# Ranking stage of a four-layer graph kernel: the block test moves from VectorE to ScalarE and GpSimd, and the compared row becomes 16-bit

### What is the reference?

```python
edge_index = jnp.stack([src, dst])
h = jnp.maximum(_layernorm(x, axis=-1), 0.0)
x = x + _L0_gnn_ref(h, edge_index, edge_attr_32, ...)   # three attention layers over the edges
h = jnp.maximum(_layernorm(x, axis=-1), 0.0)
x = x + _L1_gnn_ref(h, edge_index, ...)                 # degree-normalised messages
h = jnp.maximum(_layernorm(x, axis=-1), 0.0)
x = x + _L2_gnn_ref(h, src, dst, edge_weight)           # three hops of weighted sums
h = jnp.maximum(_layernorm(x, axis=-1), 0.0)
x = x + _L3_gnn_ref(h, edge_index, ...)                 # eight gated matmuls per node
```

### What does the change do?

VectorE no longer writes `pbi`. In its place ScalarE computes, for each key, the distance from the middle of the partition's block, `away = |key / 512 - p - 511/1024|`, in 32-bit floats (98x125, one ACTIVATE with the function Abs), and GpSimd asks whether that is below 0.5, which holds for the keys of block p and no others. The bias `-(p + 511/1024)` is written once, into `mid`, by VectorE. ScalarE's two ACTIVATEs of tile n stand in its program ahead of the copies of tile n, and wait for `down` of tile n-2, the last reader of their buffer. Apart from that, `K.iota` has 16-bit integers in place of 32-bit floats; only L285 and L287 read it.

```diff
-F32, I32, BF16 = mybir.dt.float32, mybir.dt.int32, mybir.dt.bfloat16
+F32, I32, BF16, I16 = mybir.dt.float32, mybir.dt.int32, mybir.dt.bfloat16, mybir.dt.int16
...
-        pbi = {(k, b): s.sb(f"pbi_{k}{b}", [K.NP, P], I32) for k in KEYS for b in (0, 1)}
+        mid = s.sb("mid", [K.NP, 1])
+        away = {(k, b): s.sb(f"away_{k}{b}", [K.NP, P]) for k in KEYS for b in (0, 1)}
...
         @block.scalar
         def _(act):
+            act.wait_ge(s.s_mid, 1)
+            act.wait_ge(K.s_keys0, 32)
             for c in peeled(act, K.NCH):
+                if again(c):
+                    act.wait_ge(K.s_keys1, 32)
                 for t in range(T):
                     n = c * T + t
+                    for k in KEYS:
+
+                        if again(c) or t > 1:
+                            act.wait_ge(s.by_name[f"down_{k}"], n - 1)
+                        nc.scalar.activation(away[k, t % 2][:], keyb[k][0:K.NP, bass.ds(n * P, P)], ACT.Abs,
+                                             bias=mid[:], scale=1.0 / LO).then_inc(s.by_name[f"part_{k}"], 1)
                     for k in KEYS:
                         act.wait_ge(s.by_name[f"counted_{k}"], n + 1)
...
             nc.vector.memset(zb[:], 0.0).then_inc(s.s_zero, 1)
+            nc.vector.tensor_scalar(mid[:], K.part[0:K.NP, :], -1.0, -(LO - 1) / (2.0 * LO), ALU.mult,
+                                    ALU.add).then_inc(s.s_mid, 1)
...
                 n, b = c * T + t, t % 2
-                if again(c) or t > 1:
-                    v.wait_ge(s.by_name[f"down_{k}"], n - 1)
-                nc.vector.tensor_scalar(pbi[k, b][:], keyb[k][0:K.NP, bass.ds(n * P, P)], 9, None,
-                                        ALU.arith_shift_right).then_inc(s.by_name[f"part_{k}"], 1)
-
                 v.wait_ge(s.by_name[f"counted_{k}"], c * T + max(t, 1))
...
-                        nc.gpsimd.tensor_scalar(ohpt[k, b][:], pbi[k, b][:], K.part[0:K.NP, :], None,
-                                                ALU.is_equal).then_inc(s.by_name[f"down_{k}"], 1)
+                        nc.gpsimd.tensor_scalar(ohpt[k, b][:], away[k, b][:], 0.5, None,
+                                                ALU.is_lt).then_inc(s.by_name[f"down_{k}"], 1)
...
-            K.iota, K.part = sb(c1, "iota", [D, LO]), sb(c1, "part", [D, 1])
+            K.iota, K.part = sb(c1, "iota", [D, LO], I16), sb(c1, "part", [D, 1])
```

More of the change, by code:

```diff
@@ L189, in ranks @@
 def ranks(nc, K, a):
-    with phase(nc, "rank", ["s_cast", "s_tp", "s_zero"]
+    with phase(nc, "rank", ["s_cast", "s_tp", "s_zero", "s_mid"]
                + [f"{n}_{k}" for n in ("part", "down", "along", "copied", "looked", "counted", "dotted") for k in KEYS]
```

### What does the profiler show before the change?

One profiled execution on the slowest core, in us unless ns is written; L12 is line 12 of the kernel. 1 busy time (PEld: TensorE's weight loads), 2 busy tenths in 40 slices (PEclk: granted clock), 3 DMA queues, 4 the chain that ended last, 5 costly groups with the idle time before them and its releaser, 6 DMA issues. The chain is left out here.

```text
span 5220.0 us, 59933 instructions
## 1 busy us (share of the span) xinstructions
PE 3146.5 (60%) x11618; PEld 1736.6 (33%) x11618; DVE 3434.8 (66%) x11144; ACT 2266.7 (43%) x5188; POOL 2288.7 (44%) x1913
## 2 busy tenths in 40 slices
PE   4776777773766584861214533332322389999998
PEld 1223444450444242441113412222322233333333
DVE  6995666663766686875455533445445378888888
ACT  2335877873554252543541210002323255555554
POOL 3556766712663452524314447777888800000000
PEclk9998999985787796985556655555555599999999
DMA  2003444432332131216649923443333322222221
GB/s 108 0 0 78 119 113 113 117 104 57 84 86 66 40 62 31 60 44 134 167 112 192 218 49 77 79 79 82 81 79 80 74 77 81 77 79 81 75 81 62
DMA packets 663013, 443.52 MB, mean 85 GB/s; under 512 B 280210, under 2 KB 589695, under 8 KB 662403
## 3 DMA queue, kind: packets, MB, share of 16 engines
q1 hardware_dynamic: 388376, 261.22, 18.1%
q0 software_dynamic: 128000, 96.21, 9.8%
q10 hardware_dynamic: 146381, 83.38, 5.7%
HBM read 233.67 MB, written 210.61 MB: 85 GB/s over the span
## 5 line engine op out<-in xcount | busy, mean ns | idle before, releaser
L1964 PE MATMUL last_ps_z<-k_w,last_at 128*128 128x512 f32 x1568 | 746.8, 609 | 0.0
L2058 DVE SCALAR_TENSOR_TENSOR last_res<-last_zc,last_gate,last_res 128x128 f32<-128x128 f32 (+1 forms) x1960 | 558.2, 346 | 41.9 <-issue 1.3
L608 POOL DMA_INDIRECT gat_g<-gat_out,gat_rec x200 | 252.3, 1261 | 399.8 <-DMA gat_rec<-records_d 314.1
L1964 PEld LDWEIGHTS last_ps_z<-k_w,last_at 128*128 128x128 f32 x1568 | 275.2, 190 | 319.8 <-issue 319.8
L608 POOL DMA_INDIRECT gat_g<-in_x,gat_rec x200 | 254.0, 1270 | 267.5 <-issue 244.6
L2019 ACT ACTIVATE last_zc<-last_ps_z 128x768 f32<-128x768 f32 x392 | 319.8, 816 | 63.1 <-PE last_ps_z L1964 44.9
L1227 POOL DMA_INDIRECT hop_g<-hop,hop_rec x200 | 251.5, 1258 | 91.3 <-issue 57.3
L1352 POOL DMA_INDIRECT gate_g<-hops_sum,gate_rec x200 | 244.2, 1221 | 76.2 <-issue 60.4
L1340 POOL DMA_INDIRECT node_rows<-gate_row,gate_rec x200 | 250.2, 1251 | 61.0 <-issue 60.4
L1544 POOL DMA_INDIRECT first_recinf<-node_info,first_recidx x200 | 242.4, 1212 | 77.0 <-issue 60.6
L1374 PE MATMUL gate_ps_m<-k_ident,gate_msg 125*128 125x125 f32 x100 | 27.4, 429 | 383.8 <-DVEq L1468 383.8
(11 more groups left out here) (334 smaller groups left out, 9051.6 us busy)
## 6 DMA issues: line engine op xcount, KB each, us to landing
node_rows<-first_row SPq DMA_DIRECT2D x97, 528.0 KB
last_row<-node_rows SPq DMA_DIRECT2D x97, 528.0 KB
first_x<-in_x SPq DMA_DIRECT2D x97, 256.0 KB
out<-last_res SPq DMA_DIRECT2D x97, 256.0 KB
gat_out<-gat_orow SPq DMA_DIRECT2D x75, 224.0 KB
hop<-hop_orow ACTq DMA_DIRECT2D x50, 224.0 KB
gat_rec<-records_d SPq DMA_DIRECT2D x75, 84.0 KB
k_keyb_src<-in_src ACTq DMA_DIRECT2D x1, 6000.0 KB, 19.5
```

Of the source, the lines that this page charges most:

```text
L608: nc.gpsimd.indirect_dma_start(g[w][:, k * T + t, :], None, src[:, :], bass.IndirectOffsetOnAxis(ap=rec[w][:].bitcast(I32)[:, t, word:word ...
L1964: return nc.tensor.matmul(ps_z[b][0:q, hs, :], at_[c % 2][:, t, 0:q], K.w3[:, hs, :], start=start, stop=not start)
L2058: nc.vector.scalar_tensor_tensor(out=res[w][0:q, t, :], in0=zc[c % 2][0:q, t, k, :], scalar=gate[c % 3][0:q, t, k:k + 1], in1=before, op0= ...
```

### How fast was the old version?

| | us |
|---|---|
| median of 3 runs (5224.92 to 5232.48) | 5228.34 |
| the profiled execution | 5221.8 |
| its span, first to last instruction | 5220.0 |
| busy VectorE / TensorE / ScalarE / GpSimd in it | 3434.8 / 3146.5 / 2266.7 / 2288.7 |

### Did it help?

The kernel now needs 1.5% less time.

The changed kernel takes 5150.99 us (median of 4 runs, 5141.28 to 5155.29) against 5230.41 (4 runs, 5224.92 to 5234.93): a ratio of 0.9846 with a 95% interval of 0.9828 to 0.9864, that is 79 us or 1.5% faster. The forecast was a saving of 60 us.

The account below looks back on a forecast made before the run. VectorE was taken to bound the ranking phase; 0.27 us a tile for `pbi` and 0.33 for the 16-bit row, over 100 tiles, give 60 us saved: 5168 us. The forecast's own range was 5150 to 5185, the whole range 5146 to 5208.

Parts of the forecast that it names:

- VectorE bounds the phase, and a tile's saving comes off the total: Ranking phase: VectorE sets the pace at 3.25 us a tile, so what a tile saves counts a hundred times.
- `pbi`, 27 us: VectorE's two `pbi` instructions take 0.27 us a tile, hidden by nothing; over 100 tiles 27 us go.
- The 16-bit row, 33 us: VectorE's one-hots read 16-bit integers at up to twice the rate, saving 0.33 us a tile, 33 us over 100 tiles.
- TensorE, ScalarE and GpSimd have room: Other engines stay under the new 2.65 us tile: TensorE 2.28, ScalarE 1.98 to 2.14, GpSimd 1.9 to 2.6 at most.
- Where the compares come to lie: GpSimd's src compare is ready before its look; the dst compare, ending at s + 6.0, lies beside the next one-hots.
- The loop's first tile keeps its 0.47 us, sequencer's work: VectorE's extra 0.47 us in each loop's first tile is address work and stays; bounds 11 us either way.
- TensorE's clock: Ranking phase: falls of TensorE's granted clock to 1.2 GHz were treated as a risk, costing some 1.6 us each.
- The rival that put TensorE at the lower clock: Ranking phase: one clock fall in each of 24 loops costs 38 us, leaving 22 saved: 5206 us; chance 0.10.
- The sum: Ranking phase: 100 x (0.27 + 0.33) = 60 us saved, giving 5168 us for the median.
- GpSimd makes VectorE wait: A compare that began first keeps VectorE's one-hots out: 3.0 us a tile, 25 to 28 us saved, 5201; chance 0.20.
- The 16-bit row brings nothing: VectorE's one-hots gain nothing from 16-bit input; only `pbi` goes: 27 us saved, 5201 us; chance 0.10.
- slower by 60 us: Both compares put their full 0.6 us into VectorE's path: 3.85 us a tile, 5288 us; chance 0.05.

Follow-up runs that it names:

- e1: The changed kernel with the compared row (`K.iota`) back in 32-bit floats; 5181.1 us, ratio 0.9912 to the kernel before.
- e4: The kernel before, with only the wait at each loop body's first tile shortened to the count of tile n-2; 5219.0 us, ratio 0.9975.
- e5: The changed kernel with GpSimd's compares held until VectorE has written `ohp_src` of their tile; 5188.0 us, ratio 0.9909 to the kernel before.
- e2: The kernel before with only the 16-bit row put in; 5203.6 us, ratio 0.9951.
- e8: The changed kernel with compares held until `ohp_src` of their tile is written and the row in 32-bit floats; 5202.0 us, ratio 0.9938 to the kernel before.
- e9: The changed kernel with compares held until `ohp_src` is written, reading 0.5 from a per-partition tensor; 5186.0 us, ratio 0.9909 to the kernel before.

### Why the prediction came out as it did

- *VectorE bounds the phase, and a tile's saving comes off the total.* Held. The tile went from 3.25 to 2.59 us.
- *`pbi`, 27 us.* Consistent with e1, which has everything but the row: its regular tile is 0.34 us shorter than before (2.91 against 3.25), the 0.27 of `pbi` and the 0.07 of `ohp_dst`. It was not removed by itself.
- *The 16-bit row, 33 us.* Held, in mechanism and nearly in size: 0.32 us in a regular tile (e1), 32 us over 100. `ohc` gave its 0.13 to 0.14 us; `ohp` gave some 0.02, where I had 0.03. That the phase shows only 28.7 us for it in e1 is the wait of the bodies' first tiles, which is 0.13 us longer with the 16-bit row (0.21 against 0.09 over a regular tile). The price in the Trainium skill, "VectorE: DVE Perf Modes", section "The perf-mode tier table", from which the prediction worked out an estimate of 0.13 us for `ohc`, agrees with the trace (0.40 to 0.26).
- *TensorE, ScalarE and GpSimd have room.* Held: looks start on VectorE's `ohc_src`, the ACTIVATE taken at 0.4 us lasted 0.40, the compares 0.53 to 0.60.
- *Where the compares come to lie.* Missed. I had the dst compare end at s + 6.0, beside the one-hots two tiles on. It ends at 245.42, that is s + 5.18 for s = 240.24, a hundredth ahead of them. The look starts at s + 0.63 and not at s + 0.8; the src compare follows the first of ScalarE's two distances (over at 244.20, the compare at 244.40) and does not wait for the second, behind which I had put it; and the instructions, which I had added end to end, overlap by up to 0.1 us. So the 0.07 us of `ohp_dst` by which a compare beside it had lengthened it, and which I "leave in" as 0.08, went: 7 us missing from the sum.
- *The loop's first tile keeps its 0.47 us, sequencer's work.* This step failed in its cause. It is a wait for TensorE's count of the tile ahead (e4), and since TensorE's looks now begin sooner, it shrank to 0.21 or 0.22 (2.81 against 2.59): 24 x 0.25 = 6 us more. My bound of 11 us either way held it, by luck of the size.
- *TensorE's clock.* I had the falls as a risk only. They went, and what they cost before, 5.7 us by e4 and 4.7 to 5.4 by the lengths of the bodies, is the third missing term. The rival that put TensorE at the lower clock was excluded: the fear was for a fall per body, and the clock is 1.00 all through the phase. Its price had a slip: 2.14 us less 0.37 of room is 1.77 and not 1.6, so 24 falls would have cost 42 us and given 5210, just above the upper end of the range.
- *The sum.* 27 + 32 + 7 + 6 + 5.7 = 78 against the 77.3 us that the phase lost; no term is known to better than about 1 us. That is 17 us more than the 60 of the forecast, all of it from waits and delays that I had kept at their old size. The three were left out or mistaken, and they all happened to add to the gain: the median of 5151 us lies at the very edge of the 5150 to 5185 that I had given the forecast itself. (The lower end of the whole range is another slip: 5168 - 11 - 8 is 5149, not 5146.)
- *GpSimd makes VectorE wait.* Did not occur, since in three tiles of four they don't meet, and in the fourth `ohc_dst` beside the compare loses some 0.04 us. When made to meet (e5) it cost 0.21 us in a regular tile and 26 us of phase, near the price that I gave this rival. But it came by 0.1 us pieces, not by the full blocking from which I had worked it out.
- *The 16-bit row brings nothing; slower by 60 us.* Both excluded, by e1 and e2 and by the tile's 2.59 us.

### What carries over to other kernels?

Before a bounding engine's work is handed to others, list also the small waits that sit in its idle time now: each has a releaser and a time, and when the releaser moves, the wait moves with it; here they were worth about a quarter of the gain. A gap that comes once in a loop body should be set against the ends of the other engines' instructions and against the code's wait values before it is called loop overhead. And what helper instructions cost depends on where they come to lie beside the bounding engine: the same two compares cost nothing, 7 or 26 us of phase.

### What did the runs show of the hardware?

- A `tensor_scalar` on VectorE that reads 16-bit integers and writes bf16 has a step of 0.26 us at 125x512, against 0.40 with 32-bit floats; at 125x98 it is 0.16 against 0.18.
- GpSimd's compare of 98x125 beside VectorE's one-hots lasts 0.53 to 0.56 us with a constant beside 16-bit one-hots (e5) and 0.59 to 0.69 beside 32-bit ones (e8); VectorE pays 0.21 and 0.11 us a tile. With a number of each partition the src compare lasts 0.86 (e9), 0.96 (e2) and 1.29 us (before), and VectorE pays 0.03 to 0.08.
- An ACTIVATE (Abs) of 98x125 with a bias of each partition, from 32-bit integers to 32-bit floats, lasts 0.40 us and follows another after 0.30 to 0.31.
- In a phase whose TensorE work comes in bursts, taking out the once-a-body idle gap of 1.4 to 1.95 us ahead of a look (e4) went with ten recorded falls of the granted clock becoming none; a body with a fall was 0.1 to 1.4 us longer than the others' median.
